# Neighbour gathers that leave out empty picks, over rows filled with zeros by ScalarE

## The diff under test

The number of an empty pick gets 65536 added, which lies past the table's end, and each indirect transfer has a bound, so that such a row is left out of it. Because the buffer's places of those rows would otherwise keep old data, ScalarE fills the whole buffer (128 x 6400 elements) with zeros before the tile's gathers start. VectorE makes the large number in two small operations ahead of the picks. GpSimd waits for the fill in place of the `agg` of tile k - 2, for which ScalarE now waits.

```diff
--- before.py
+++ after.py
@@ -54,6 +54,7 @@
 ROOT_GUESS = 0x5F3759DF
 LEAKY_SLOPE = 0.2
 NEG_BIG = -9e15
+NO_ROW = float(1 << 16)
 CHUNKS = NODES // 512
 
 
@@ -187,6 +188,7 @@
         col_keys = sb("col_keys", [P, TOP, GROUP])
         keys = sb("keys", [P, 2, TOP * GROUP])
         top_keys = sb("top_keys", [P, TOP])
+        no_row = sb("no_row", [P, PICKS])
         picks = sb("picks", [P, 2, PICKS], u32)
         rows = sb("rows", [P, 2, PICKS * CH])
 
@@ -237,7 +239,7 @@
         zeros_made, zero_row_stored, zero_stored = sem("zeros_made"), sem("zero_row_stored"), sem("zero_stored")
         x_norm_loaded, adj_pick_loaded, x_upd_loaded = sem2("x_norm_loaded"), sem("adj_pick_loaded"), sem2("x_upd_loaded")
         h_upd_loaded, adj_att_loaded, x1_att_loaded = sem2("h_upd_loaded"), sem("adj_att_loaded"), sem2("x1_att_loaded")
-        rows_loaded = sem2("rows_loaded")
+        rows_loaded, rows_zeroed = sem2("rows_loaded"), sem("rows_zeroed")
         h_stored, x1_stored, result_stored = sem2("h_stored"), sem2("x1_stored"), sem2("result_stored")
         dve_done = sem("dve_done")
         ln_shift_made, h_made = sem("ln_shift_made"), sem("h_made")
@@ -362,13 +364,14 @@
                     if at(k, 1):
                         for stored in h_stored:
                             pool.wait_ge(stored, NORM_LEAD // 2 * 16)
-                    wait(pool, agg_made, k - 1)
+                    wait(pool, rows_zeroed, k + 1)
                     hold(pool, picks_made, k + 1)
                     for i in range(PICKS):
                         pool.indirect_dma_start(
                             out=rows[:, slot, i * CH:(i + 1) * CH], out_offset=None,
                             in_=first_table if "f" in stages else table,
                             in_offset=bass.IndirectOffsetOnAxis(ap=picks[:, slot, i:i + 1], axis=0),
+                            bounds_check=TABLE_GRAPHS * TABLE_ROWS - 1, oob_is_err=False,
                         ).then_inc(rows_loaded[slot], 16)
 
             run_steps(pool, step)
@@ -607,7 +610,12 @@
                             return done(dve.max(eight, now))
                         return done(dve.match_replace(then, eight, now, 0.0))
 
-                    dve.tensor_scalar(picks[:, slot, :], top_keys[:, 0:PICKS], -1.0,
+                    if part == KEY_PARTS - 1:
+                        return done(dve.tensor_scalar(no_row[:], top_keys[:, 0:PICKS], 0.0, NO_ROW, ALU.is_le, ALU.mult))
+                    if part == KEY_PARTS:
+                        return done(dve.scalar_tensor_tensor(no_row[:], top_keys[:, 0:PICKS], -1.0, no_row[:],
+                                                             ALU.mult, ALU.add))
+                    dve.tensor_scalar(picks[:, slot, :], no_row[:], 1.0,
                                       table_base[:, bass.ds(k // TILES_PER_GRAPH, 1)], ALU.mult,
                                       ALU.add).then_inc(picks_made, 1)
 
@@ -616,8 +624,8 @@
                     last_key = grouped
 
                 leaky_after = NORM_PARTS - 1 if "u" in stages and "p" not in stages else 0
-                for part in range(max(NORM_PARTS, KEY_PARTS)):
-                    if part < KEY_PARTS and "p" in stages:
+                for part in range(max(NORM_PARTS, KEY_PARTS + 2)):
+                    if part < KEY_PARTS + 2 and "p" in stages:
                         last_key = key_part(part)
                     if part < NORM_PARTS and ("n" in stages or "u" in stages):
                         last_norm = norm_part(part)
@@ -648,6 +656,17 @@
                 wait(act, nbr_ps_made, tile * 2)
                 act.activation(nbr_sign[:], adj_pick[:], ACT.Sign).then_inc(nbr_made, 1)
 
+            def zero_rows(tile, slot):
+
+                wait(act, agg_made, tile - 1)
+                if at(tile, 0):
+                    act.wait_ge(h_made, NORM_LEAD)
+                if at(tile, 1):
+                    for stored in h_stored:
+                        act.wait_ge(stored, NORM_LEAD // 2 * 16)
+                act.activation(rows[:, slot, :], ones[:, 0:1].broadcast_to([P, PICKS * CH]), ACT.Copy,
+                               scale=0.0).then_inc(rows_zeroed, 1)
+
             def square_sign(tile):
 
                 for half in range(2):
@@ -692,6 +711,8 @@
                     act.wait_ge(ha_ps_made, upd + 1)
                     wait(act, y_made, upd)
                     act.activation(ha_t[:].rearrange("p j n -> p (j n)"), update_ps[:], ACT.Copy).then_inc(ha_t_made, 1)
+                if "p" in stages:
+                    zero_rows(k, slot)
                 if "u" not in stages and "a" in stages:
                     add_s1()
                 if "m" in stages:
```

## The computation

```python
# x: (8, 2048, 256) f32, adj: (8, 2048, 2048) int32, zeros and ones
# entry (i, j) is 1 with probability 0.015625 * w[i] * w[j], w[i] ~ (1 + i) ** -0.5, mean of w is 1
def layer0(A, X, W, b):                    # X = relu(layernorm(x))
    mask = A != 0
    scores = where(mask, -arange(N), -inf)
    vals, idx = top_k(scores, 25)          # the 25 neighbours of lowest index
    valid = vals > -inf                    # a row with fewer neighbours has empty picks
    feats = where(valid[..., None], X[idx], -inf)
    agg = feats.max(axis=2)
    agg = where((degree <= 25)[..., None], maximum(agg, 0.0), agg)
    return relu(concat([X, agg], -1) @ W + b)
def layer1(h, adj, W, a):                  # h = relu(layernorm(x)) of the new x
    wh = h @ W
    e = leaky_relu(s1[:, :, None] + s2[:, None, :], 0.2)   # s1 = wh @ a[:256], s2 = wh @ a[256:]
    return softmax(where(adj > 0, e, -9e15), axis=2) @ wh
x = x + layer0(adj, h0, W0, b0)
x = x + layer1(h1, adj, W1, a1)
```

## Where the time went without the edit

| what | value |
|---|---|
| time, median of 3 (lowest to highest) | 4700.0 us (4697.31 to 4703.17) |
| span of the profiled execution | 4697.5 us |
| GpSimd busy | 3501.3 us, 75% |
| VectorE busy | 3523.5 us, 75% |
| TensorE busy | 2454.6 us, 52% |
| ScalarE busy | 1785.0 us, 38% |
| chain that ended last | POOL 66%, issue 22%, PE 5%, DVE 5%, DMA 2%, ACT 1% |
| queue of the gathers (q0) | 153600 packets, 419.64 MB, 33.4% of 16 engines |
| HBM | 756.02 MB read, 54.53 MB written, 173 GB/s |

### Profiler output for the unedited kernel

One profiled execution on the slowest core, in us unless ns is written; L12 is line 12 of the kernel. 1 busy time (PEld: TensorE's weight loads), 2 busy tenths in 40 slices (PEclk: granted clock), 3 DMA queues, 4 the chain that ended last, 5 costly groups with the idle time before them and its releaser, 6 DMA issues.

```text
span 4697.5 us, 52963 instructions
## 1 busy us (share of the span) xinstructions
PE 2454.6 (52%) x13312; PEld 1921.1 (41%) x13312; DVE 3523.5 (75%) x7348; ACT 1785.0 (38%) x2162; POOL 3501.3 (75%) x3228
## 2 busy tenths in 40 slices
PE   2333354555555455455455456555545545545569
PEld 1222243444444344344344334434434434434458
DVE  6666777777777787777777778777777778777766
ACT  2221243344344344334334334433434333433346
POOL 6777777777777777777777777777777777777720
PEclk9555566777677677677767777767777776777789
DMA  6555655566555665556555665556655565555533
GB/s 233 163 159 150 184 176 179 173 180 182 172 179 172 179 182 174 178 176 176 183 177 176 178 172 183 180 170 181 175 179 180 173 177 173 166 173 171 151 113 108
DMA packets 320523, 811.26 MB, mean 173 GB/s; under 512 B 69475, under 2 KB 184934, under 8 KB 287462
## 3 DMA queue, kind: packets, MB, share of 16 engines
q0 software_dynamic: 153600, 419.64, 33.4%
q1 hardware_dynamic: 114182, 343.20, 20.6%
q10 hardware_dynamic: 52704, 48.00, 2.9%
HBM read 756.02 MB, written 54.53 MB: 173 GB/s over the span
## 4 chain that ended last, share of the span: by engine, by line
POOL 66%; issue 22%; PE 5%; DVE 5%; DMA 2%; ACT 1%; POOLq 0%; SPq 0%; DVEq 0%; ACTq 0%
POOL rows L368 66%; DVE agg L459 3%; PE att_ps L791 3%; DMA rows<-first_table,picks 1%; PE update_ps L811 1%; DMA rows<-table,picks 1%; PE pt_ps L783 1%; DVE top_keys L607 0%; DVE keys L608 0%; PE update_ps L807 0%; PE update_ps L812 0%; DMA table<-h_out 0%; ACT prob_t L684 0%; DMA adj_pick<-adj 0%; POOLq L89 0%
## 5 line engine op out<-in xcount | busy, mean ns | idle before, releaser
L368 POOL DMA_INDIRECT rows<-table,picks x2800 | 3113.8, 1112 | 853.2 <-issue 852.0
L459 DVE TENSOR_REDUCE agg<-rows 128x64 f32<-128x1600 f32 x512 | 1432.3, 2818 | 807.3 <-DMA rows<-table,picks 720.7
L807 PE MATMUL update_ps<-ident,h_upd 128*128 128x128 f32 x256 | 86.1, 440 | 1942.5 <-DVE agg L459 1942.5
L791 PE MATMUL att_ps<-wh,prob_t 128*128 (+1 forms) x4096 | 1051.4, 408 | 0.0
L791 PEld LDWEIGHTS att_ps<-wh,prob_t 128*128 128x128 f32 x4096 | 809.6, 205 | 115.6
L807 PEld LDWEIGHTS update_ps<-ident,h_upd 128*128 128x128 f32 x256 | 37.0, 204 | 1971.6 <-issue 1106.6
L694 ACT ACTIVATE ha_t<-update_ps 128x512 f32<-128x512 f32 x128 | 76.4, 597 | 1636.2 <-PE update_ps L807 1636.2
L811 PE MATMUL update_ps<-w_sb,ha_t 128*128 128x256 f32 x1024 | 476.8, 646 | 92.4 <-ACT ha_t L694 92.4
L684 ACT ACTIVATE prob_t<-pt_ps 128x512 f32<-128x512 f32 x512 | 291.4, 597 | 607.4 <-PE pt_ps L783 604.6
L368 POOL DMA_INDIRECT rows<-first_table,picks x400 | 380.2, 950 | 142.7 <-issue 138.3
L811 PEld LDWEIGHTS update_ps<-w_sb,ha_t 128*128 128x128 f32 x1024 | 322.5, 330 | 212.6 <-ACT ha_t L694 143.7
(11 more groups left out here) (78 smaller groups left out, 3049.9 us busy)
## 6 DMA issues: line engine op xcount, KB each, us to landing
adj_pick<-adj SPq DMA_DIRECT2D x128, 1024.0 KB, 5.3
adj_att<-adj SPq DMA_DIRECT2D x128, 1024.0 KB, 4.9
rows<-table,picks POOLq DMA_INDIRECT x2800
x_upd<-x SPq DMA_DIRECT2D x128, 128.0 KB
x_rows<-x ACTq DMA_DIRECT2D x128, 128.0 KB, 2.4
x_att<-x_rows SPq DMA_DIRECT2D x128, 128.0 KB
out<-result ACTq DMA_DIRECT2D x128, 128.0 KB, 2.5
h_upd<-table SPq DMA_DIRECT2D x112, 128.0 KB
```

Source lines behind the costliest of these rows:

```text
L368: pool.indirect_dma_start(out=rows[:, slot, i * CH:(i + 1) * CH], out_offset=None, in_=first_table if "f" in stages else table, in_offset= ...
L459: return dve.tensor_reduce(out=agg[:, quarter], in_=rows[:, slot, :].rearrange("p (k c) -> p c k", c=CH)[:, quarter, :], axis=AX.X, op=ALU ...
L791: last = pe.matmul(att_ps[:, 0:CH + 1], prob_t[:, q, j, :], wh[:, bass.ds(place, 1), :], start=node_tile == 0, stop=node_tile == TILES_PER ...
```

## Timing with the edit

The kernel now needs 3.8% more time.

The changed kernel takes 4878.8 us (median; 4872.8 to 4880.5) against 4700.7 us on the same chip: ratio 1.0378, 95% interval 1.0363 to 1.0393. That is 178 us slower. The profiled execution has a span of 4875.6 us, 178.1 us over the one before.

The account below looks back on a forecast made before the run. GpSimd's gather issue was taken to bound the kernel; the fill-lengthened loop of 71.2 us against 70.6 us of issuing adds 33 us of waits, less landing gives some back: 4725 us, range 4640 to 4880 us.

Parts of the forecast that it names:

- a loop that never limited the kernel: Maximum to picks 31 us, a tile's gathers 35.3, landing 4.8: 71.2 us over two tiles, against 70.6 us of issuing.
- That GpSimd bounds the kernel where the change acts: GpSimd issues 25 gathers for each of 128 tiles, about 35.3 us a tile, and hardly ever waits for picks or buffers.
- That the bound would change a gather by little, unshown by any row,: In GpSimd's gathers, the bounds test was assumed to change an instruction's 950 to 1112 ns by little.
- That fewer rows don't shorten the time: About a seventh of the gathered rows go, but the DMA queues aren't what ends last; less landing gives some back.
- The rival, that a left-out row spares GpSimd descriptor work,: 5% off a 1112 ns gather shortens a tile's gathers by 1.4 us; time near 4650 us; chance of faster 0.27.
- That the fill would use up the slack of a loop from the maximum over the picks to the gathers, 33 us,: ScalarE's fill delays the picks; about 0.3 us a tile, over 110 tiles, appears as waits of GpSimd.
- The landing of 4.8 us: Loop term: time from a tile's last gather ending at 532.06 to its maximum beginning at 536.85.
- The leaky step's delay: On VectorE, the fill of near 6.3 us ahead of the add of s1 moves this step by some 4.5 us.
- The picks moved: Delayed with the leaky step, plus 0.3 us for two VectorE steps: from 26.3 to 31 us after the maximum's start.

## Review

### Why the forecast missed

**The main cause: the bound makes every gather instruction of GpSimd about 50 ns longer, and GpSimd's instructions set the time.** The kernel's 3200 gathers rose from a median of 947 to 1002 ns, which is 176 us beside 178 measured. With only the bound added to the kernel before, no row left out and nothing filled, the median was 998 ns and the time 150 us, or 3.2%, up (4838.0 against 4687.6 us). With the bound taken off the changed kernel, and empty picks fetching the row of zeros again, the median was 946 ns and the time 4728.4 us. The rest of the 3.8% is the fill's, by a way told below.

The forecast was 4725 us, with a range of 4640 to 4880 us. The direction was right and the cause was not: its 25 us came from a loop that never limited the kernel. That 4878.8 us lies just inside the range is luck, as no term led there.

**That GpSimd bounds the kernel where the change acts** was right. The number of gathers stayed 3200, the 0.30 us between two stayed, and GpSimd's busy time grew by 179.5 us while the span grew by 178.1.

**That the bound would change a gather by little, unshown by any row,** is the step that failed. The term was left at zero in the sum. Its size had to be multiplied by the count: with 3200 instructions in a row, each ns is 3.2 us, so "little" needed to mean under 8 ns for a forecast of 25 us to hold. The measured 51 to 55 ns are 5 to 6% of an instruction, and cost 150 us by themselves.

**That fewer rows don't shorten the time** was right, and so was the estimate that a seventh of them go (13.8% of the bytes). With every pick left out the gathers moved 1.84 MB instead of 361.71 and the kernel took 4886.0 us, no less than the changed kernel. A gather took 998 ns whether 128 rows were fetched or none. The Trainium skill (DMA: Bandwidth & Descriptors, section "SWDGE vs HWDGE vs iDMA") says that on this path a GpSimd core runs code to compute the descriptors. The trace agrees in so far as the instruction's time doesn't follow the bytes: it is 998 ns with 419.64 MB fetched and with 1.84, and the queue has 153600 packets both times.

**The rival, that a left-out row spares GpSimd descriptor work,** is refuted by the same run: the median stayed at 998 ns even with all rows left out.

**That the fill would use up the slack of a loop from the maximum over the picks to the gathers, 33 us,** had nearly the right size for a wrong reason, which is luck. The fill without the bound cost 0.84%, 41 us (4728.4 against 4687.6 us), but GpSimd waited 2.4 us in all for picks and 1.2 us for the fill. The slack was not used up: a tile's picks lay ready 5.7 us (median) before its first gather in the kernel before, and still 3.5 us with the fill and no bound.

Several terms of the loop were too large. The landing of 4.8 us, from a tile's last gather to its maximum, was read at one late tile; the median over all tiles is 2.5 us. The fill took 5.53 us, not 6.3. The leaky step's delay was put at 4.5 us, where the forecast's own terms, 6.3 us of fill less 2.1 us of slack, give 4.2; in the middle of the changed kernel it came 3.4 us later (22.0 instead of 18.6 us after the maximum's start). The picks moved by 3.9 us and not 4.8 (26.0 to 29.9 us). With 2.5 us of landing, and the picks ready 30.1 us after the maximum's start, the loop over two tiles is 67.9 us, under the 70.6 us that the gathers take to issue.

**The fill's cost came another way,** through VectorE. A gather that begins while VectorE runs the leaky step of the attention is held until that step is nearly over, and one that begins in its masked scores through the mask step that follows too; one that began before the step is not. In the trace of the kernel before, 111 of 112 gathers that began inside a leaky step were held, by 1.7 us in the mean, and none of the 57 that only ran into one. With the fill ahead of the add of s1 and no bound, the leaky step waited 2.6 us a tile for the add (284.1 us in 110 waits). The held gather then began 0.24 us into the step instead of 0.42, so more of the step was left to sit out. The mean gather was 1122 instead of 1112 ns at the same median, 28 us, and 5 us were lost at the start, where the first gather now stands behind the first fill. With the fill moved behind the add, so that the leaky step was on time again, the ratio fell from 1.0084 to 1.0013 and the mean gather to 1110 ns.

With the bound in place the fill costs as much: with every pick left out the kernel took 4886.0 us, against 4838.0 us with the bound alone on the same chip, at the same median of 998 ns. In the changed kernel this is hidden. The bound, by its other rhythm, shortened what a gather of the main stage (the 2800 for graphs 2 to 8) takes above its median, in the mean, from 165 to 157 ns, and the fill brought it back to 166. That is why 3200 x 55 ns alone seems to explain the whole loss. That the places of the gathers in VectorE's steps shift so is read from the traces; no run took such a step away.

**The chain of waits** misled here. In the changed kernel it gives GpSimd 25% and VectorE 18%, as though the bottleneck had moved. The busy time and the waits of GpSimd told the truth: it waited 0.6 us for another engine, and the rest of its idle time while gathers ran was the gap of 0.30 us between instructions.

### What to carry to other kernels

Where one engine issues thousands of instructions back to back, an option on that instruction is the change to cost first: multiply any unknown by the count before calling it small, and time one run with the option alone. Ask of a saved transfer whether it ends last; here leaving rows out saved 58 MB and no time. A fill on an engine with time to spare can be nearly free (0.13% here), but put it behind the operations that another engine waits for; ahead of them it cost 0.8%. And compare means as well as medians: here one hid what the other showed.

### What the runs showed of the hardware

- The bound on an indirect transfer of 128 rows of 1 KB lengthened GpSimd's instruction from 946 or 947 ns to 998 to 1002 ns, with no row, a seventh of them or all past the bound. The packets of its queue stayed 153600 also where nothing was fetched. A register move of 29 ns came with each, inside the unchanged gap of 0.30 us.
- GpSimd's gathers are held if they begin while VectorE runs the masked scores or the leaky step (1.97 to 3.43 us in the tile shown instead of 0.95), and not if they began before the step (0 of 57 at the leaky step). They are not held by the 2.8 us maximum (717 gathers ran wholly within one of its instructions, none over 956 ns). This makes about 4.2 us of each tile's 35 us. A gather held through the scores ended 0.12 us (median) after the mask step, one held by the leaky step 0.82 us after it. The Trainium skill (SBUF — State Buffer, section "Who interferes with whom") describes a port pair shared by the two engines that one of them locks at a time. The traces agree with a lock, by these counts, but no run isolates it. That the place of such a step matters is shown by the run with the fill moved: 1.0013 instead of 1.0084.
- ScalarE wrote 6400 elements from a broadcast column in 5.53 us while gathers ran into the other buffer, and with the fill in its late place the gathers were no slower (1110 against 1112 ns).
